# A graph kernel with table rows gathered in later stages, blanks in a chain of matmuls, and one family of one-hots made by ScalarE

**Profiler page.** The page is one execution under the profiler, slowest core; times in us unless marked ns, Lnnn a source line. Parts: engine busy times, 40 slices in busy tenths (PEclk is TensorE's granted clock), DMA queues, the critical chain, the costliest instruction groups (busy, mean ns, idle before and its releaser), DMA issues. The chain is left out here.

```text
span 3635.3 us, 50535 instructions
## 1 busy us (share of the span) xinstructions
PE 2171.2 (60%) x12900; PEld 1612.3 (44%) x12900; DVE 2440.7 (67%) x5031; ACT 872.8 (24%) x2257; POOL 2119.5 (58%) x1847
## 2 busy tenths in 40 slices
PE   2667777824754438888870488676766631114874
PEld 1224555513544325666650377555655521113552
DVE  7997888847757718999963699666666644553221
ACT  0003444412110015555530144322222200000000
POOL 4865777766720007777740356437676656773776
PEclk9999999965975579999985799865565655556986
DMA  2001222310335441111111100023333344333210
GB/s 98 17 14 45 59 62 74 74 33 22 124 101 183 149 87 32 31 31 31 31 50 1 36 0 1 13 69 58 52 52 56 52 114 140 113 108 84 66 65 30
DMA packets 155874, 223.40 MB, mean 61 GB/s; under 512 B 87605, under 2 KB 102521, under 8 KB 154146
## 3 DMA queue, kind: packets, MB, share of 16 engines
q1 hardware_dynamic: 80462, 174.94, 15.4%
q0 software_dynamic: 68544, 33.77, 7.3%
q10 hardware_dynamic: 6804, 13.97, 1.0%
HBM read 164.63 MB, written 63.98 MB: 63 GB/s over the span
## 5 line engine op out<-in xcount | busy, mean ns | idle before, releaser
L2155 POOL DMA_INDIRECT TT<-XS,idY x200 | 363.4, 1817 | 189.2 <-ACT XS L2170 113.5
L1619 POOL DMA_INDIRECT XS<-T,riI x200 | 230.2, 1151 | 324.2 <-issue 318.5
L1951 POOL TENSOR_TENSOR l1e_Gd<-XS,LG 128x320 f32 (+1 forms) x200 | 171.3, 877 | 273.4 <-POOLq L1943 165.9
L480 POOL DMA_INDIRECT XS<-in_x_dram,srcG x200 | 268.7, 1344 | 66.1 <-issue 66.1
L2287 POOL DMA_INDIRECT XS<-TT,gI x200 | 225.2, 1126 | 105.3 <-issue 61.8
L480 POOL DMA_INDIRECT RO<-RT,srcG x200 | 219.9, 1100 | 104.7 <-issue 63.5
L480 POOL DMA_INDIRECT XD<-in_x_dram,dstG x200 | 223.2, 1116 | 90.7 <-issue 63.2
L2447 POOL DMA_INDIRECT out_dram<-l3c_R,dstS x200 | 212.7, 1063 | 87.2 <-issue 62.1
L914 PE MATMUL l3a_en_ps<-M,l3a_en_sfl 128*2 (+1 forms) x400 | 46.6, 309 | 315.6 <-DVEq L2309 315.6
L1635 POOL TENSOR_TENSOR l1c_Y<-l1c_Y,attB 128x320 f32<-128x320 f32 x200 | 162.9, 815 | 94.2 <-ACT l1c_Y L1678 92.8
L612 PE MATMUL dn_blank<-ones 128*128 128x512 bf16 x798 | 202.2, 386 | 9.0 <-PEq L86 9.0
(11 more groups left out here) (450 smaller groups left out, 6247.8 us busy)
## 6 DMA issues: line engine op xcount, KB each, us to landing
l0e_S<-srcP SPq DMA_DIRECT2D x25, 576.0 KB
l0c_s_S<-dstP SPq DMA_DIRECT2D x25, 512.0 KB
l0e_s_S<-dstP SPq DMA_DIRECT2D x25, 512.0 KB
l1c_S<-dstP SPq DMA_DIRECT2D x50, 256.0 KB
l1g_S<-dstP SPq DMA_DIRECT2D x25, 512.0 KB, 4.7
XS<-srcP SPq DMA_DIRECT2D x25, 512.0 KB, 3.9
l3c_s_S<-dstP SPq DMA_DIRECT2D x25, 512.0 KB
M<-in_x_dram SPq DMA_DIRECT2D x25, 448.0 KB
```

The costliest lines, as they stand in the source:

```text
L480: pool.indirect_dma_start(out=to[:, t_, :], out_offset=None, in_=table, in_offset=bass.IndirectOffsetOnAxis(ap=index[:, t_:t_ + 1], axis=0 ...
L1619: pool.indirect_dma_start(out=XS[:, t_, :], out_offset=None, in_=T1, in_offset=bass.IndirectOffsetOnAxis(ap=riI[:, t_:t_ + 1], axis=0), bo ...
L1951: last = eng.tensor_tensor(Gd[:, hf % 2, j, :, :], XS[:, bass.ds(t_, 1), :].broadcast_to([P, H, D]), LG[:, 1, bass.ds(t_, 1), :].rearrange ...
L2155: pool.indirect_dma_start(out=TT, out_offset=bass.IndirectOffsetOnAxis(ap=idY[:, t_:t_ + 1], axis=0), in_=R[:, v % 2, j, :], in_offset=Non ...
```

**Timings so far.**

| | before |
|---|---|
| time, median of 3 (us) | 3642.58 |
| profiled execution: its own time / span (us) | 3636.97 / 3635.3 |
| mean granted TensorE clock | 0.769 of full |
| busy share PE / PEld / DVE / ACT / POOL | 60% / 44% / 67% / 24% / 58% |
| `tables`: VectorE's loop (us from the start) | about 70 to 286 |
| `dense` begins (first node load) | 294.8 |
| `l0c` begins / first iota of `l0e` | 912.8 / 1070.9 |
| joined stage | about 2402 to 2952 |

**Reference program.**

```python
h = relu(layernorm(x)); x = x + L0(h)   # per dst: standard deviation of h[src]; 0 where count <= 1
h = relu(layernorm(x)); x = x + L1(h)   # GATv2 attention, layernorm, two dense layers, layernorm
h = relu(layernorm(x)); x = x + segment_sum(value[:, None] * h[col], row)            # L2
h = relu(layernorm(x)); x = x + L3(h)   # out_deg and in_deg scaling, segment_sum, @ W + b, relu
```

**Modification.** It does six things. (1) In `tables`, the high one-hot of the source is no longer a comparison on VectorE: ScalarE makes it as Relu(1 - (iota - hi)^2), with one Sqrt of a single column in every loop turn. (2) `RO` is no longer gathered in `dense`: tiles 0 to 94 are gathered in `l0c` and 95 to 199 in `l0e`. (3) Eight gathers of `XS` move from `tables` to `dense`, and `XD` is split 130 / 70 over `dense` and `l0a`, where it was 56 / 72 / 72 over `dense`, `l0a` and `l0c`. (4) The arithmetic on `RO` (twelve steps of VectorE) moves from a stage of its own to the end of `l0e`. (5) `hit` in `l0e` has half its tiles and is waited for twice a chunk. (6) In the joined stage the eight steps of the chain are taken as 3, 3, 2 in three places where they were 2, 2, 2, 2 in four, and a blank matmul of 512 columns stands between the two matmuls of each step.

```diff
-        XS_EARLY, XS_DENSE = 112, 88
-        XD_DENSE, XD_FIRST = 56, 128
+        XS_EARLY, RO_SQUARES = 104, 95
+        XD_DENSE = 130
...
+                        dve.memset(unit[:, :], 1.0)
+                        step(dve.tensor_scalar(minus[:, :], hi[:, 0, :], -1.0, None, ALU.mult))
+                        dve.sem_inc(s_hi, 1)
...
-                                dve.tensor_scalar(ohh[:, u, j, 0, :], hiI[:, :], hi[:, 0, bass.ds(t_, 1)],
-                                                  None, ALU.is_equal)
...
+                    @block.scalar
+                    def _(act):
+                        act.wait_ge(s_hi, 1)
+                        def body(i, u):
+                            c = i * 2 + u
+                            if u == 0:
+                                act.activation(root1[:, :], unit[:, :], ACT.Sqrt)
+                            act.wait_ge(s_fr, c + 1)
+                            for j in range(U):
+                                act.activation(away[:, u, j, :], hiI[:, :], ACT.Square,
+                                               bias=minus[:, bass.ds(c * U + j, 1)]).then_inc(s_away, 1)
+                            act.wait_ge(s_away, c * U + U)
+                            act.activation(ohh[:, u, :, 0, :], away[:, u], ACT.Relu, bias=unit[:, 0:1], scale=-1.0)\
+                                .then_inc(s_ohs, 1)
...
                             pe.wait_ge(s_oh, c + 1)
+                            pe.wait_ge(s_ohs, c + 1)
...
@@ tail_pe and tail_act @@
-            between(0)
             keep(pe, q["blank"], of_n)
...
-            between(1)
+            between(0)
...
-            between(2)
+            between(1)
...
@@ dense @@
-                        gather_tiles(pool, RO, RT, srcG, 0, NT, last_row, s_g)
                         gather_tiles(pool, XS, x, srcG, XS_EARLY, NT, last_row, s_g)
                         gather_tiles(pool, XD, x, dstG, 0, XD_DENSE, last_row, s_g)
...
@@ first_messages @@
-                        gather_tiles(pool, XD, x, dstG, XD_DENSE, XD_FIRST, last_row, s_g)
+                        gather_tiles(pool, XD, x, dstG, XD_DENSE, NT, last_row, s_g)
...
@@ the stage between dense and first_messages @@
-                after_gather(dve, step)
-                step(dve.memset(M[:, :, D:W1], 1.0))
+                s_one = sem("ones_column")
+                dve.memset(M[:, :, D:W1], 1.0).then_inc(s_one, 1)
+                dve.wait_ge(s_one, 1)
...
@@ means_and_squares @@
-                        gather_tiles(pool, XD, x, dstG, XD_FIRST, NT, last_row, s_g)
+                        gather_tiles(pool, RO, RT, srcG, 0, RO_SQUARES, last_row, s_g)
...
@@ update @@
+                        gather_tiles(pool, RO, RT, srcG, RO_SQUARES, NT, last_row, s_g)
...
-                                    hit[:, j, :], S2[:, u, j:j + 2, :].rearrange("p g j -> p (g j)"),
+                                    hit[:, j % (G // 2), :], S2[:, u, j:j + 2, :].rearrange("p g j -> p (g j)"),
...
-                            last.then_inc(s_w, 1)
-                            eng.wait_ge(s_w, c + 1)
+                                if j % (G // 2) == G // 2 - 1:
+                                    last.then_inc(s_w, 1)
+                                    eng.wait_ge(s_w, c * 2 + j // (G // 2) + 1)
...
+                        dve.wait_ge(s_g, 16 * (NT - RO_SQUARES))
+                        of_t = t[:, :, :, :].rearrange("p u g d -> p (u g d)")
+                        lone, row, other = (of_t[:, n * NT:(n + 1) * NT] for n in range(3))
+                        step(dve.tensor_scalar(lone, RO[:, :, 0], 0.0, None, ALU.is_equal))
...
+                        step(dve.tensor_copy(gI[:, :], row))
+                        step(dve.tensor_scalar(OD[:, :], RO[:, :, 1], 1.0, None, ALU.max))
...
@@ tails_and_sums @@
+                CHAIN = (range(0, 3), range(3, 6), range(6, G))
...
-                            for j in range(2 * part, 2 * part + 2):
+                            for j in CHAIN[part]:
                                 eng.matmul(pS[:, j % 2, 0:D], S2[:, u, j, :], m[:, u, j, :], start=True, stop=False)
+                                keep(eng, q["blank"], 1)
                                 of = R[:, u, j - 1, :] if j else R[:, 1 - u, G - 1, :]
                                 wait_past(eng, s_go, v * G + j)
                                 eng.matmul(pS[:, j % 2, 0:D], S1[:, u, j, :], of, start=False, stop=True)\
                                     .then_inc(s_d, 1)
```

More of the change, by code:

```diff
@@ L216, in gnn_program @@
         RO = sb_in(early, "RO", [P, NT, 2])
-        RI = sb_in(early, "RI", [P, NT])
-        gF = sb_in(early, "gF", [P, NT])
         tab_st = ExitStack()
@@ L498, in tables @@
                 ohh = t("ohh", [P, 2, U, 3, P], f16)
+                away = t("away", [P, 2, U, P])
+                minus = room([P, NT]); unit = t("unit", [P, 1]); root1 = t("root1", [P, 1])
                 pT = ps_in(st, "pT", [P, 3, 512])
@@ L501, in tables @@
                 s_tab = sem("tb_tab")
-                s_i = sem("tb_iota"); s_oh = sem("tb_onehots"); s_fr = sem("tb_free"); s_t = sem("tb_tables")
+                s_i = sem("tb_iota"); s_oh = sem("tb_onehots"); s_hi = sem("tb_high"); s_away = sem("tb_away"); s_ohs = sem("tb_srchigh"); s_fr = sem("tb_free"); s_t = sem("tb_tables")
                 TURNS = NT // U // 2
@@ L567, in _ @@
                         dve.sem_inc(s_tab, 1)
+                    @block.scalar
[12 more added lines that the diff above has]
+                                .then_inc(s_ohs, 1)
+                        with act.Fori(0, TURNS) as i:
+                            body(i, 0)
+                            body(i, 1)
                     @block.tensor
@@ L838, in _ @@
                         last_row = pool.to_reg(N - 1)
-                        gather_tiles(pool, RO, RT, srcG, 0, NT, last_row, s_g)
                         gather_tiles(pool, XS, x, srcG, XS_EARLY, NT, last_row, s_g)
                         gather_tiles(pool, XD, x, dstG, 0, XD_DENSE, last_row, s_g)
-                        pool.wait_ge(s_g, 16 * (NT + NT - XS_EARLY + XD_DENSE))
+                        pool.wait_ge(s_g, 16 * (NT - XS_EARLY + XD_DENSE))
                     @block.sync
@@ L1104, in _ @@
                         last_row = pool.to_reg(N - 1)
-                        gather_tiles(pool, XD, x, dstG, XD_DENSE, XD_FIRST, last_row, s_g)
-                        pool.wait_ge(s_g, 16 * (XD_FIRST - XD_DENSE))
+                        gather_tiles(pool, XD, x, dstG, XD_DENSE, NT, last_row, s_g)
+                        pool.wait_ge(s_g, 16 * (NT - XD_DENSE))
                     @block.sync
@@ L1111, in _ @@
                         ends_sp_done(sp, q)
[L1113 to L1127, removed]
         with phase(), nc.Block() as block:
@@ L1131, in _ @@
             def _(dve):
-                step = Steps(dve, "ri_dve")
-                after_gather(dve, step)
-                step(dve.memset(M[:, :, D:W1], 1.0))
+                s_one = sem("ones_column")
+                dve.memset(M[:, :, D:W1], 1.0).then_inc(s_one, 1)
+                dve.wait_ge(s_one, 1)
         first_messages()
@@ L1152, in _ @@
                         last_row = pool.to_reg(N - 1)
-                        gather_tiles(pool, XD, x, dstG, XD_FIRST, NT, last_row, s_g)
-                        pool.wait_ge(s_g, 16 * (NT - XD_FIRST))
+                        gather_tiles(pool, RO, RT, srcG, 0, RO_SQUARES, last_row, s_g)
+                        pool.wait_ge(s_g, 16 * RO_SQUARES)
                     @block.sync
@@ L1205, in gnn_program @@
         means_and_squares()
-        early.close()
         carries("l0d", D, into=True)
@@ L1219, in update @@
                 Wt = sb_in(st, name + "_Wt", [P, 2 * P])
-                hit = sb_in(st, name + "_hit", [P, G, 2 * P], bf16)
+                hit = sb_in(st, name + "_hit", [P, G // 2, 2 * P], bf16)
+                s_g = sem(name + "_gathered")
                 jI = sb_in(st, name + "_jI", [P, P], i32); jF = sb_in(st, name + "_jF", [P, P])
@@ L1230, in _ @@
                         pool.iota(pI_[:, :], [[1, 1]], channel_multiplier=1).then_inc(s_io, 1)
+                        last_row = pool.to_reg(N - 1)
+                        gather_tiles(pool, RO, RT, srcG, RO_SQUARES, NT, last_row, s_g)
                     @block.sync
@@ L1274, in _ @@
                         step.base, step.k = per * NCH + 2, 0
+                        dve.wait_ge(s_g, 16 * (NT - RO_SQUARES))
+                        of_t = t[:, :, :, :].rearrange("p u g d -> p (u g d)")
+                        lone, row, other = (of_t[:, n * NT:(n + 1) * NT] for n in range(3))
+                        step(dve.tensor_scalar(lone, RO[:, :, 0], 0.0, None, ALU.is_equal))
+                        step(dve.tensor_scalar(row, lone, float(FAR), -1.0, ALU.mult, ALU.add))
+                        step(dve.tensor_tensor(row, row, RO[:, :, 0], ALU.add))
+                        dve.tensor_copy(riI[:, :], row)
```

(15 more changed lines are left out.)

**Forecast.** It took four different things to set the end where the change acts, and summed -30 (tables) - 38 (dense) + 4 (means and squares) + 8 (update) - 10 (joined) = -66 us, about 3577 us, range 3525 to 3622.

**After the run.** The kernel now needs 1.8% less time.

The kernel after takes 3576.64 us, the median of 4 runs (3569.14 to 3582.51); the kernel before took 3641.28 us beside it, also the median of 4. The ratio is 0.9822, 95% interval 0.9802 to 0.9842: 64.6 us faster, or 1.8%. The prediction was 3577 us. The profiled execution of the kernel after has a span of 3580.8 us, 54.5 us less than that of before.

What follows compares the result with a forecast made beforehand.

Steps and rivals of the forecast that it cites:

- VectorE's pitch in the tables stage: Tables stage: dropping one comparison takes 0.16 us off each of 200 tiles, 32 us, of which 30 are kept.
- ScalarE's Squares and Relu: Tables stage: ScalarE, idle there before, needs about 1.3 us a pair of tiles, under VectorE's new 1.8.
- the way to a slower kernel: Joined-stage clock unchanged, blanks add 75 us, ScalarE's reload cancels the tables saving: about 3655 us; chance of slower 0.04.
- Dense ends on VectorE: Dense stage: with 226 GpSimd gathers instead of 344, VectorE ends the stage, 38 us less.
- the index arithmetic only moves: Arithmetic on `RO`: it only changes place, at about 4 us.
- 95 gathers overrun the stage of means and squares: Stage of means and squares: 95 gathers take about 140 us, ending some 4 us past the stage's present end.
- The second wait and the DMA of 105 gathers: Update stage: the second wait a chunk and 105 more gathers' DMA cost about 8 us.
- The joined stage, 10 us less, give or take 35: Joined stage: blanks fill waits at full clock, add time at half clock, may bring full clock to more turns; 10 us less.

**Why the prediction was right, and where its steps were not.**

The main cause of the 64.6 us is that two stages had each been held up by one engine, VectorE in the tables stage and GpSimd in the dense stage, and the change took work off just that engine. The largest part is the source's one-hot in the tables stage, moved from VectorE to ScalarE: with it put back alone the kernel took 3608.96 us, 32.3 us more than the 3576.64 us of the kernel after. The second is the gathers taken out of the dense stage and spread over later ones: with them all put back the kernel took 3600.21 us, 23.6 us more. The third is the joined stage, where the chain's new grouping and its blanks together gave 20.6 us (3597.28 us with both undone). The three come to 76.5 us, 12 more than the change gained; against them stand the update stage's loop, 4.5 us longer, and a growth of stages whose code did not change.

- **VectorE's pitch in the tables stage, 0.16 us a tile on 200 tiles, 30 of 32 us kept: right.** The loop fell from 219.8 to 188.7 us, 31.1 us. ScalarE's Squares and Relu, taken at about 1.3 us a pair of tiles, took 1.19 ((67.8 + 50.8) / 100). But the sum left out the load of the function set, which comes again in each of 50 loop turns, 1283 ns a load and 64.2 us in all: with it ScalarE was busy 181 of 189 us, just under VectorE's 187. The loads stand at the line of the one-column Sqrt; no run left that line out. The forecast had met the reload only as part of the way to a slower kernel, with the stage saving nothing; it came, and the stage saved 31 us all the same. The Trainium skill, in "ScalarE: Activation LUTs", section "What ACT_TABLE_LOAD costs", gives about 1283 ns a load, as this trace has it, and for a switch to another set a drain of about 1380 ns on top, which did not show in these loads of the same set: from the end of the activation before a load to the start of the one behind it 1.31 us passed; "ScalarE activation tables: per-element evaluation and per-set limits", section "Table sets in the compiler and the runtime", says that the back end places these loads block by block, and 50 loads in 50 loop turns agree.
- **Dense ends on VectorE once GpSimd has 226 gathers instead of 344, 38 us less, and the index arithmetic only moves: right.** The stretch behind VectorE's last dense work fell by 41.6 us, of which 4.2 is the arithmetic, which came back at the end of the update stage; so the gathers gave 37.4 us. GpSimd then stood idle for 142 us before its next stage, so the dense stage had room for many more gathers than it was left with.
- **95 gathers overrun the stage of means and squares by some 4 us: the mechanism was right, the size was not.** The 95 gathers took 138.6 us where about 140 were forecast, but the stage ended 11.6 us later. With 72 gathers instead of 95 this was gone and the kernel took 3566.74 us. Most of the excess is 7 to 8 of the 10.5 us between the end of GpSimd's last gather and the next stage's first load, with the DMA engines at rest; it was in no row that the forecast rested on.
- **The second wait and the DMA of 105 gathers cost the update stage about 8 us: too much, and the part for DMA was wrong.** The loop lost 4.5 us, 0.18 us a chunk (178.3 us before), and took as long with no gather in it (182.5 us) as with 105 (182.8) or 128 (182.9). That these 4.5 us are the second wait is what is left, and not shown.
- **The joined stage, 10 us less, give or take 35: right in sign, half in size, and the cause was named only in part.** It gave 20.5 us in the profiles. The full clock did come to more turns, as the forecast hoped: the granted clock went from 0.59 to 0.76, and the turns of 26 us disappeared, in which it had been at 1.2 GHz for all or most of the time. That denser work is the reason is not shown: by busy time TensorE was as dense before, 2.00 of 2 us in the windows from 2520 to 2536, at 1.2 GHz throughout. And the forecast gave the clock to the blanks alone and did not price the grouping 3, 3, 2. With the blanks taken out and the grouping kept, the kernel took 3575.57 us, no more than with them; with six blanks and the old grouping 3567.84 us. By the chain's time in the profiles this is the fastest form of the stage: 519.8 us, where the grouping alone took 525.2, both together 527.4 and neither 550.8. Either lifts the clock, and the two together give no more than one.

By the two profiles the terms of the sum erred by -1 (tables), 0 (dense, the arithmetic left out), +8 (means and squares), -4 (update stage, the arithmetic left out) and -10 us (joined stage), a minus meaning less time than forecast: together they gave 73 us where 66 were forecast, and yet the profiled span fell by only 54.5 us and the median by 64.6. The rest lies mostly in stages whose code did not change: from `l1a` to the joined stage the kernel after took 10.1 us more than the one before, and the six other kernels 5 to 8 us more; behind the joined stage it took 6.2 us more, and the others 1 to 7. So the hit to the microsecond is luck: misses of 8 and 10 us had opposite signs, a growth that nobody forecast made up for what the stages gave on top, and the four runs of the kernel after alone spread over 13 us. No run tested why the unchanged stages grew.

**What to carry to other kernels.**

Find for each stage the engine that is busy without a break, or that ends last behind a barrier, and price a change by what it takes off that engine: pitch times count from neighbouring rows was good to 2 us here (31.1 us for 32, and 138.6 us for 140). When work is moved behind another stage's compute, leave slack there and not just room by the mean pitch, since 23 gathers too many cost 11 us, while another stage had 142 us to spare. Where the chain of a stage runs at half clock in some turns, look at the clock turn by turn before adding filler: another order of the same matmuls may do the same as blanks, as it did here, and only one of the two needs to be paid for. Try each alone.

**What the runs showed of the hardware.**

- A gather on GpSimd took 1.0 us where VectorE was idle, 1.06 to 1.18 us on average beside the f32 work of the dense stage and of the means and squares, and often 1.85 us beside the f16 comparisons of the tables stage before the change (mean 1.63 us). One comparison a tile less brought the mean of 94 gathers from 1571 to 1302 ns. The Trainium skill, in "SBUF — State Buffer", section "SBUF: two separate sides", says that GpSimd cannot write its descriptors while VectorE runs an operation in a mode that takes the port pair that the two share; these rows agree with it, though none shows the ports.
- Sqrt, Square and Relu ran behind one load a turn, so they share a set, and still the set was loaded again at the head of each of the 50 loop turns, with 1.31 us from the end of one activation to the start of the next, across the load (200.39 to 201.70).
- Eight blanks a turn in the chain's waits cost about 1 us in the fastest turns (21.8 us with them, 20.8 without, with the new grouping in both).
- TensorE stayed at 1.2 GHz through some 18 us of unbroken busy time (2519.3 to 2537.8) in the slow turns before the change. Six blanks of 512 columns a turn, or the same matmuls in another order, made the turns of 26 us vanish. What of the work makes the clock rise stays open.
